# A new order of the transformer layers' round, and some steps of the scan stage moved by one

## The chip, the cores and the metric

The kernel runs on one core of a Trainium2 chip. The time is the device time of one execution in microseconds (us), as the median of several runs. Engines are named as in the profile: PE is TensorE's matmul unit (PEld its weight load), DVE VectorE, ACT ScalarE, POOL GpSimd and SP SyncE, which here issues the DMAs. All of them take their instructions in the order in which the program gives them and wait for each other through semaphores.

## What is computed

A batch of 64 images of 224 x 224 and 64 texts of 32 rows. Three parts follow each other; all in float32.

```python
# 1. a small vision transformer: 197 tokens (196 patches and a class token), 128 wide, 8 heads, 4 layers
for i in range(DEPTH):
    y = layernorm(h, ln1_w[i], ln1_b[i])
    q, k, v = qkv(y)
    attn = softmax(q @ k.T * scale)
    h = h + ((attn @ v) @ proj_w[i] + proj_b[i])
    y = gelu(layernorm(h, ln2_w[i], ln2_b[i]) @ fc1_w[i] + fc1_b[i])
    h = h + (y @ fc2_w[i] + fc2_b[i])
# 2. text rows appended (229 rows an image), a selective scan (Mamba) in both directions
h = concatenate([layernorm(h), txt], axis=1)
#   h_t = exp(delta * A) * h_(t-1) + delta * B * u,   y_t = sum over 16 states of C * h_t, gated by silu(z)
h = h + x1 * silu(z) + x2 * silu(z) + skip
# 3. two triangular linear maps with a gelu between
h = h + triu(gelu(triu(layernorm(h))))
```

## The kernel before

Channels lie on the 128 partitions, tokens along the free dimension. Two images make a unit, so there are 32 units. The program has three stages, one behind the other: the patches (about 0 to 380 us of the profile), the layers (to about 3640 us) and the scan stage with the last maps (to the end).

**Layers.** A layer of a unit is one round of `rnd`, 4 x 32 = 128 rounds in all. Every engine runs the same list of steps, `ticks` (L339 on), and takes from it what is its own. A step is a name, a unit relative to the round's own (0), an index i and a half t; so one round works on the attention of unit 0, the last steps of the unit before (-1, its projection and first map; -2, its second map) and the normalisation and q, k, v of the unit behind (1). The index i is one of 4 groups of four heads of one image. For each i:

- `scores` (PE L625, two halves of the 197 rows): q k, only to get each row's maximum; DVE reduces each half (L836, two instructions).
- `max` (DVE L841 to L847): the 2 x 4 maxima of a row are split into three bfloat16 parts, four small instructions each of which waits for the one ahead.
- `mrow` (PE L634, DVE L851): the parts are transposed on PE and copied by DVE to a row in SBUF.
- `keys` (PE L644 and L646, ACT L731, two halves): k q with the maxima added, then exp.
- `values` (PE L654, DVE L856): the weighted sums with the sums of exps; DVE spreads the latter over the rows by a shuffle.
- `norm` (ACT L736 and L738, DVE L860): one over the sum, and the product.

Beside these run the chains: `p_var`, `p_qk`, `p_res` (DVE L810 and L811, behind which POOL splits the rest into parts, L521 and L524, and SP moves them to the `stack` that `scores` reads), `p_v`, `t_proj`, `t_var`, `t_fc1`, `t_fc2`. PE and the engine behind it use fixed PSUM banks: scores two, keys two, one for values, and banks 5 to 7 for everything else, so a step waits for the one that used its bank.

**Scan stage.** A unit has 16 steps, one a state: `step` is two scans (DVE L1488, one a direction) and two products (L1496), `decay` the exps for the next step (ACT L1410), `ahead` the input two steps ahead (POOL L1160), `spread` the transfer, three steps ahead, that copies a row of B and C to all partitions (SP L1095, 916 KB; it waits for the product four steps back, and POOL for its landing), `sum` the matmuls that add up (PE L1286 and L1288). Between the steps stand the pieces of the units before and behind: `BETWEEN` gives for each of the 16 steps the pieces that come behind it, and an engine takes its own in that order. `cvd` is four ACT instructions (L1363, L1364) that the step size delta is made of, `dt` the matmul ahead of it; `sd_exp`, `sd_ln`, `sd_err` (DVE L1478), `sd_cor` and `sd3` (POOL) are its softplus; `su_...` the same for the other softplus; `f_...` are the last layernorm and the maps; `n_...` the norm of a unit to come; `store` is the two transfers of the result (SP L1076, L1077).

Of the kernel before, what the change touches and what calls it, by code (L numbers as in the profile page):

```python
# [21 lines left out]
P = 128  # L22
# [28 lines left out]
def early_fusion(nc, x, txt, conv_w, conv_b, cls_token, pos_embed, ln1_w, ln1_b, qkv_w, qkv_b,  # L51
# [25 lines left out]
    with ExitStack() as ctx:  # L77
# [260 lines left out]
        def ticks(prep, tail, old, cur=True, fold=False, sq=False):  # L338


            if tail:
                yield "keys", -1, 3, 0
                yield "values", -1, 2, 0
            if cur:
                yield "scores", 0, 0, 1
                yield "max", 0, 0, 0
# [6 lines left out]
            if tail:  # L353
                yield "keys", -1, 3, 1
            if cur:
                yield "mrow", 0, 0, 0
            if tail:
                yield "norm", -1, 2, 0
            for i in range(3):
                if i == 0 and prep:  # L360
                    yield "p_qk", 1, 0, 0
                if i == 2 and tail:
                    yield "t_var", -1, 0, 0
                if cur:
                    yield "scores", 0, i + 1, 1
                    yield "keys", 0, i, 0
                    yield "max", 0, i + 1, 0
                if i > 0 and cur:
                    yield "values", 0, i - 1, 0
                if i == 0 and tail:  # L370
                    yield "values", -1, 3, 0
                if i == 1 and tail:
                    yield "t_proj", -1, 0, 0
                if i == 2 and tail:
                    yield "t_rstd", -1, 0, 0
                if i == 2 and sq:
                    yield "p_sq", 2, 0, 0
                if i < 2 and cur:
                    yield "scores", 0, i + 2, 0
                if i == 0 and prep:  # L380
                    yield "p_res", 1, 0, 0
                if i == 0 and fold:
                    yield "fold", 0, 0, 0
                if cur:
                    yield "keys", 0, i, 1
                    yield "mrow", 0, i + 1, 0
                if i == 1 and tail:
                    yield "t_sq", -1, 0, 0
                if i > 0 and cur:
                    yield "norm", 0, i - 1, 0  # L390
                if i == 0 and tail:
                    yield "norm", -1, 3, 0
                if i == 1 and prep:
                    yield "p_v", 1, 0, 0
# [1140 lines left out]
```

## Time and profile before

| | |
|---|---|
| time, median of 3 runs | 5693.39 us (5643.81 to 5701.86) |
| the profiled execution | 5681.82 us, its span 5680.1 us |
| PE busy | 4929.2 us (87%), granted clock 0.937 of 2.4 GHz |
| DVE busy | 4366.9 us (77%) |
| ACT busy | 3699.5 us (65%) |
| POOL busy | 1829.0 us (32%) |

The shares are means over three stages with different limits, so they say little by themselves; the rows further down are taken stage by stage. In a row of instructions in order of time the columns are start, length (both us), engine, line, operation and tile, a count where several are merged, and in brackets how long the engine had stood idle ahead of it and what ended that. Matmuls overlap in these rows: what PE takes for one is the distance from its start to the start of the next.

### The profile page before, as it was taken

Reading aid. Unit: us, or ns where it says so; the run is one execution under the profiler, and the core shown is the slowest. Engines: PE = TensorE matmul, PEld = TensorE weight load, DVE = VectorE, ACT = ScalarE, POOL = GpSimd, SP = SyncE. Lnnn points to the kernel's source line nnn. Section 1 sums busy time; section 2 is a strip of 40 time slices with the busy share of each in tenths; the row PEclk is TensorE's granted clock in tenths of the full one; section 3 lists DMA queues with packets and bytes.
Section 4 is the critical chain, followed back from the end, with each engine's and each line's share of the span. In section 5 each row is a group of like instructions: output and inputs, shape, how many; then the busy total and the mean of one; then the engine's idle time right before and its main releaser. Section 6 shows DMA issues by size and latency. Waiting matters only on the chain. (4 is left out here: it accounts for less than half of the span.)

```text
span 5680.1 us, 106746 instructions
## 1 busy us (share of the span) xinstructions
PE 4929.2 (87%) x29773; PEld 2797.0 (49%) x29773; DVE 4366.9 (77%) x9915; ACT 3699.5 (65%) x6819; POOL 1829.0 (32%) x1049
## 2 busy tenths in 40 slices
PE   7989999989999989999989999678887887887886
PEld 2226666656666656666656666333333333333332
DVE  2018777778777777777778777379999999999997
ACT  4536666667666666666667666476766766766764
POOL 0001011001111001111010011067778778778775
PEclk9989999999999999999999999789999999999998
DMA  9964333333333333333333333157767667777675
GB/s 107 111 71 57 50 51 48 46 49 52 50 51 47 47 49 50 51 50 45 51 48 47 50 51 48 16 211 264 256 253 261 249 248 259 257 253 260 246 263 199
DMA packets 355958, 692.09 MB, mean 122 GB/s; under 512 B 44407, under 2 KB 290080, under 8 KB 355712
## 3 DMA queue, kind: packets, MB, share of 16 engines
q1 hardware_dynamic: 355712, 689.37, 51.7%
q8 instruction: 86, 1.41, 0.1%
q14 instruction: 160, 1.31, 0.1%
HBM read 523.03 MB, written 11.26 MB: 94 GB/s over the span
## 5 line engine op out<-in xcount | busy, mean ns | idle before, releaser
L731 ACT ACTIVATE arena<-ps 128x394 f32<-128x394 f32 (+1 forms) x2048 | 906.9, 494 | 853.2 <-PE ps L646 851.5
L1160 POOL TENSOR_TENSOR arena<-arena 128x916 f32<-128x916 f32 x512 | 1115.2, 2188 | 448.4 <-DMA arena<-rows_bc 436.1
L1488 DVE TENSOR_TENSOR_SCAN ps<-ps,arena 128x458 f32<-128x458 f32 x1024 | 1080.7, 1100 | 97.3 <-ACT ps L1410 63.8
L836 DVE TENSOR_REDUCE arena<-ps 128x2 f32<-128x394 f32 (+1 forms) x2048 | 1053.1, 553 | 10.3 <-PE ps L625 10.1
L521 POOL TENSOR_SCALAR arena<-arena 128x788 bf16<-128x788 f32 x128 | 108.4, 847 | 2840.0 <-DVE arena L811 2840.0
L1410 ACT ACTIVATE ps<-arena 128x456 f32<-128x456 f32 x1024 | 647.2, 643 | 481.5 <-DVE ps L1488 477.6
L644 PE MATMUL ps<-arena 96*128 96x197 bf16 (+1 forms) x4096 | 821.0, 255 | 127.8 <-DVE arena L851 120.7
L646 PE MATMUL ps<-arena 128*128 128x197 bf16 (+1 forms) x4096 | 816.5, 253 | 0.0
L1286 PE MATMUL ps<-arena,ident 128*128 128x458 f32 x1024 | 534.1, 605 | 292.3 <-DVE arena L1496 292.1
L1496 DVE TENSOR_TENSOR arena<-ps,arena 128x458 f32<-128x458 f32 x1024 | 589.9, 616 | 0.0
L625 PE MATMUL ps<-arena 96*128 96x197 bf16 (+1 forms) x4096 | 563.0, 256 | 21.8 <-DMA arena<-arena 8.9
L644 PEld LDWEIGHTS ps<-arena 96*128 96x128 bf16 (+1 forms) x4096 | 441.7, 108 | 224.6 <-DVE arena L851 147.5
L625 PEld LDWEIGHTS ps<-arena 96*128 96x128 bf16 (+1 forms) x4096 | 353.9, 107 | 360.8 <-issue 217.7
L1288 PE MATMUL ps<-arena,ident 128*128 128x458 f32 x1024 | 509.8, 581 | 0.0
L654 PE MATMUL ps<-arena 128*32 128x197 f32 (+1 forms) x8192 | 486.7, 357 | 4.4 <-issue 2.5
L646 PEld LDWEIGHTS ps<-arena 128*128 128x128 bf16 (+1 forms) x4096 | 441.6, 108 | 29.9 <-issue 28.4
L1286 PEld LDWEIGHTS ps<-arena,ident 128*128 128x128 f32 x1024 | 181.8, 199 | 509.0 <-DVE arena L1496 422.1
L223 PE MATMUL ps<-arena 112*128 112x392 f32 x512 | 341.6, 837 | 4.3 <-DVE h L256 2.3
L860 DVE TENSOR_TENSOR arena<-ps,arena 128x197 f32<-128x197 f32 x512 | 180.6, 353 | 186.1 <-ACT arena L738 186.0
L1288 PEld LDWEIGHTS ps<-arena,ident 128*128 128x128 f32 x1024 | 206.4, 202 | 218.1 <-issue 162.2
L654 PEld LDWEIGHTS ps<-arena 128*32 128x32 f32 (+1 forms) x8192 | 225.2, 114 | 141.9 <-issue 85.3
L237 ACT ACTIVATE arena<-arena 48x6256 f32<-48x6256 f32 x32 | 173.3, 5415 | 180.0 <-DMA arena<-in_x 180.0
(229 smaller groups left out, 7969.6 us busy)
## 6 DMA issues: line engine op xcount, KB each, us to landing
arena<-rows_bc SPq DMA_DIRECT2D x512, 916.0 KB, 4.5
arena<-arena SPq DMA_DIRECT2D x1536, 98.5 KB, 4.2
arena<-in_x SPq DMA_DIRECT2D x192, 196.0 KB, 19.0
out<-arena SPq DMA_DIRECT2D x32, 128.0 KB
rows_bc<-arena SPq DMA_DIRECT2D x64, 57.2 KB
out<-arena SPq DMA_DIRECT2D x32, 101.0 KB
arena<-in_txt SPq DMA_DIRECT2D x32, 32.0 KB, 4.0
arena<-in_L_tok_qkv_w SPq DMA_DIRECT2D x4, 192.0 KB
```

The costliest lines, as they stand in the source:

```text
L625: last = pe.matmul(ps[0:KT[t], hh // 2, (hh % 2) * NT:(hh % 2 + 1) * NT], qs[:, HG * g + hh, b * NT + t * P:b * NT + t * P + KT[t]], ks[:, ...
L644: pe.matmul(o, ks[:, HG * g + hh, b * NT + t * P:b * NT + t * P + KT[t]], qs[:, HG * g + hh, b * NT:(b + 1) * NT], start=True, stop=False)
L646: last = pe.matmul(o, msel[:, hh, 0:KT[t]], mrows[:, ap, 0:NT], start=False, stop=True)
L654: last = pe.matmul(ps[32 * hh:32 * hh + 32, 4, 0:NT], vau[par][0:KT[t_], b, t_, HG * g + hh, :], probs[0:KT[t_], ap, t_, hh, :], start=(t_ ...
L731: sc.activation(probs[0:KT[t], ap, t, 2 * j:2 * j + 2].rearrange("p b n -> p (b n)"), ps[0:KT[t], 2 + j, 0:2 * NT], ACT.Exp).then_inc(sems ...
L836: dve.tensor_reduce(negmax[0:KT[t], ap, t, 2 * j:2 * j + 2], ps[0:KT[t], j, 0:2 * NT].rearrange("p (b n) -> p b n", b=2), AX.X, ALU.max, n ...
L1160: pool.tensor_tensor(flat(inp[:, n % DEEP]), flat(du[:, par]), bcrep[:, n % RING, 0], ALU.mult).then_inc(sems["m_inp"], 1)
L1286: pe.matmul(ps[:, 4, 0:S2], ident[:, :], prod[:, n % DEEP, 0, :], start=False, stop=False)
L1288: pe.matmul(ps[:, 4, 0:S2], ident[:, :], prod[:, n % DEEP, 1, ::-1], start=False, stop=(n == NS - 1)).then_inc(sems["m_sum"], 1)
L1410: sc.activation(images(ps[:, k, 0:S2])[:, :, 1:S], images(delta[:, par, k])[:, :, 1:S], ACT.Exp, scale=amat[:, n:n + 1]).then_inc(sems["m_ ...
L1488: dve.tensor_tensor_scan(ps[:, 2 + k, 0:S2], ps[:, k, 0:S2], inp[:, n % DEEP, k], 0.0, ALU.mult, ALU.add).then_inc(sems["m_scan"], 1)
L1496: dve.tensor_tensor(prod[:, n % DEEP, k], ps[:, 2 + k, 0:S2], bcrep[:, n % RING, 1, k * S2:(k + 1) * S2], ALU.mult).then_inc(sems["m_prod" ...
```

## The change

In the layers the list of steps is written out anew, with all steps of a round in it as before. Scores run further ahead of keys: a round now begins with three half steps of scores done (the last steps of a round are both halves of `scores` i = 0 and the `max` of the next unit, where there was one half), and `mrow` and `max` move accordingly. `values` i = 2 goes from the next round's start to this round's end. `p_res` goes ahead of the shuffle and of the reduction of scores i = 2.

In the scan stage, `cvd`, `dbc`, `dbc_cp`, `sd_exp`, `sd3` and `du` go one step later, `dt` and `sd_ln` two; `f_var`, `f_rs`, `f_norm` one step earlier, `n_sq` too, and `n_norm`, `txt`, `n_txt`, `n_bias` one later. Three waits of PE follow the new order of the PSUM banks. `store` becomes two pieces, the second two steps later.

```diff
             if tail:
                 yield "keys", -1, 3, 0
-                yield "values", -1, 2, 0
             if cur:
-                yield "scores", 0, 0, 1
-                yield "max", 0, 0, 0
+                yield "mrow", 0, 0, 0
...
+            if prep:
+                yield "scores", 1, 0, 1
+            if cur:
+                yield "values", 0, 2, 0
+            if prep:
+                yield "max", 1, 0, 0
...
-            run(first, (("p_sq", 1, 0, 0), ("scores", 0, 0, 0)))
+            run(first, (("p_sq", 1, 0, 0), ("scores", 0, 0, 0), ("scores", 0, 0, 1), ("max", 0, 0, 0)))
...
-        BETWEEN = (("k_yn", "gate", "su3"),
-                   ("k_res", "f_center", "dt", "n_sq"),
-                   ("load", "cvd", "f_sq"),
-                   ("dbc", "f_var", "f_rs", "dbc_cp"),
-                   ("n_var", "sd_exp", "n_rs", "f_norm"),
-                   ("spill", "xz2", "f_1", "sd_ln", "n_norm"),
-                   ("txt", "f_gelu", "z_tanh", "tables", "sd_err"),
-                   ("z_half", "sd_cor", "sd3", "f_2", "n_txt", "n_bias"),
-                   ("f_add", "z_gate", "du"),
-                   ("f_T", "xz0"),
+        BETWEEN = (("k_yn", "gate", "su3", "n_sq"),
+                   ("k_res", "f_center"),
+                   ("load", "f_sq", "f_var", "f_rs"),
+                   ("dt", "cvd", "f_norm"),
+                   ("dbc", "dbc_cp", "n_var", "n_rs"),
+                   ("spill", "xz2", "f_1", "sd_exp"),
+                   ("n_norm", "f_gelu", "z_tanh", "tables", "sd_err"),
+                   ("txt", "z_half", "sd_ln", "sd_cor", "f_2"),
+                   ("n_txt", "n_bias", "f_add", "z_gate", "sd3"),
+                   ("f_T", "xz0", "du"),
                    ("xz1", "f_cp", "cv0"),
-                   ("k_center", "store", "cv1"),
+                   ("k_center", "store0", "cv1"),
                    ("k_sq",),
-                   ("k_var", "su_exp"),
+                   ("k_var", "su_exp", "store1"),
...
-                            done(pe, "f_rstd", shift(u, -4))
+                            done(pe, "dt_out", shift(u, -2), 1)
...
                         done(pe, "su_out", u)
+                        done(pe, "f_rstd", shift(u, -2))
...
-                        done(pe, "dt_out", u, 1)
+                        done(pe, "dt_out", u, 0)
...
-                        if real(u, 2):
-                            done(pe, "dt_out", shift(u, 2), 1)
+                        if real(u, 3):
+                            done(pe, "g_normed", shift(u, 3))
```

Where it stands on the engines. The rows are an engine's instructions in program order, with the line, the operation and the shape; register rows belong to the wait behind them. First DVE where a round of the layers ends and the next begins. Before, the last reduction of scores i = 0 (L836), the four instructions of `max`, then `p_var`'s product (L805) and `t_fc2`'s sum (L826):

```order
L836 TENSOR_REDUCE arena<-ps 69x2
L841 CAST arena<-arena 128x2x4
L326 REGISTER_ALU
L843 TENSOR_TENSOR arena<-arena 128x8
L845 CAST arena<-arena 128x2x4
L847 TENSOR_TENSOR arena<-arena 128x2x4
L326 ISA
L805 ISA
L805 TENSOR_TENSOR arena<-h,ps 128x394
L826 SCALAR_TENSOR_TENSOR h<-ps,arena,h 128x394
```

Now (the lines are 15 further down in the file: L851 is the reduction, L856 to L862 `max`, L866 the copy of `mrow`, L820 `p_var`'s product):

```order
L851 TENSOR_REDUCE arena<-ps 69x2
L871 STREAM_SHUFFLE arena<-ps 128x197
L856 CAST arena<-arena 128x2x4
L326 REGISTER_ALU
L858 TENSOR_TENSOR arena<-arena 128x8
L860 CAST arena<-arena 128x2x4
L862 TENSOR_TENSOR arena<-arena 128x2x4
L866 CAST arena<-ps 32x197
L326 ISA
L820 ISA
L820 TENSOR_TENSOR arena<-h,ps 128x394
L841 SCALAR_TENSOR_TENSOR h<-ps,arena,h 128x394
```

Between the reduction and `max` there is now the shuffle of `values` i = 2 (L871), and between `max` and `p_var`'s product the copy of `mrow` i = 0. Next DVE in the middle of a round, before: the shuffle of `values` i = 3 of the unit before (L856), the reduction of the first half of scores i = 2, `p_res` (L810 and L811), the copy of `mrow` i = 1 (L851), the product of `norm` (L860).

```order
L856 STREAM_SHUFFLE arena<-ps 128x197
L326 REGISTER_ALU
L836 TENSOR_REDUCE arena<-ps 128x2
L326 REGISTER_ALU
L836 TENSOR_REDUCE arena<-ps 128x2
L810 SCALAR_TENSOR_TENSOR arena<-ps,arena 128x394
L811 SCALAR_TENSOR_TENSOR arena<-ps,arena 128x394
L851 CAST arena<-ps 32x197
L860 TENSOR_TENSOR arena<-ps,arena 128x197
```

Now the end of `max` i = 1 is followed by `p_res` (L825 and L826), and the copy of `mrow` (L866) by the reduction (L851):

```order
L862 TENSOR_TENSOR arena<-arena 128x2x4
L825 SCALAR_TENSOR_TENSOR arena<-ps,arena 128x394
L826 SCALAR_TENSOR_TENSOR arena<-ps,arena 128x394
L871 STREAM_SHUFFLE arena<-ps 128x197
L866 CAST arena<-ps 32x197
L326 REGISTER_ALU
L851 TENSOR_REDUCE arena<-ps 128x2
L326 REGISTER_ALU
L851 TENSOR_REDUCE arena<-ps 128x2
L875 TENSOR_TENSOR arena<-ps,arena 128x197
```

The reduction, two instructions, has gone from ahead of that copy to behind it; `p_res` and the shuffle are still ahead of it. Last ACT in steps 2 and 3 of the scan stage, before: `cvd` (four rows of L1363 and L1364), `f_sq` (L1334), the two decays (L1410) of step 4, the first row of `f_rs`.

```order
L1363 ACTIVATE arena<-ps,arena 128x458
L1364 ACTIVATE arena<-ps,arena 128x458
L326 REGISTER_ALU
L1363 ACTIVATE arena<-ps,arena 128x458
L1364 ACTIVATE arena<-ps,arena 128x458
L326 ISA
L1334 ACTIVATE arena<-ps 128x458
L326 REGISTER_ALU
L1410 ACTIVATE ps<-arena 128x2x228
L326 REGISTER_ALU
L1410 ACTIVATE ps<-arena 128x2x228
L1324 ACTIVATE ps<-ps,eps_col 128x458
```

Now (17 lines further down): `f_sq` (L1351), `f_rs` (L1341, L1343), the two decays of step 4 (L1427), and then `cvd` (L1380, L1381):

```order
L1351 ACTIVATE arena<-ps 128x458
L1341 ACTIVATE ps<-ps,eps_col 128x458
L1343 ACTIVATE arena<-ps 128x458
L326 REGISTER_ALU
L1427 ACTIVATE ps<-arena 128x2x228
L326 REGISTER_ALU
L1427 ACTIVATE ps<-arena 128x2x228
L326 ISA x2
L1380 ACTIVATE arena<-ps,arena 128x458
L1381 ACTIVATE arena<-ps,arena 128x458
L326 REGISTER_ALU
L1380 ACTIVATE arena<-ps,arena 128x458
```

The decays of step 4 have gone from behind `cvd` and `f_sq` to ahead of `cvd`, and `f_rs` from behind them to ahead of them.

## Rows read from the trace of the kernel before

**Rows 1.** Windows: length, busy us (x instructions) by engine, PE clock, DMA share, GB/s

```profile
1500.00:2000.00 500.00, 464.85 (x3922) 305.35 (x3921) 388.77 (x1166) 334.95 (x719) 50.68 (x40) 0.94 0.37 48
...
4000.00:4500.00 500.00, 409.72 (x1056) 188.64 (x1055) 468.89 (x604) 343.55 (x553) 385.37 (x198) 0.94 0.70 253
```

**Rows 2.** Windows of line L611 alone (`t_fc2` on PE, four instructions a round)

```profile
1267.00:1953.00 686.00, 43.00 (x112) 21.74 (x113) 0.96 0.37 50
```

**Rows 3.** Windows of two successive rounds of the layers

```profile
2461.70:2488.60 26.90, 25.18 (x198) 16.20 (x197) 19.68 (x60) 16.89 (x37) 2.53 (x2) 0.87 0.34 45
2488.60:2512.00 23.40, 21.80 (x198) 14.57 (x197) 19.24 (x59) 16.68 (x37) 2.53 (x2) 1.00 0.40 52
```

**Rows 4.** PE in order of time, a round at full clock (start, length, ...)

```profile
2197.77 0.93 PE L577 MATMUL ps<-arena 128*128 128x394 f32 x2 [0.32 <-DVE arena L805]
...
2202.48 0.77 PE L625 MATMUL ps<-arena 96*69 96x197 bf16 x4
2204.22 0.26 PE L644 MATMUL ps<-arena 96*128 96x197 bf16 x1 [0.97 <-DVE arena L851]
...
2205.03 0.88 PE L654 MATMUL ps<-arena 128*32 128x197 f32 x16
...
2214.06 1.56 PE L606 MATMUL ps<-arena 128*128 128x394 f32 x4 [0.24 <-DVE arena L805]
...
2216.25 0.88 PE L654 MATMUL ps<-arena 128*32 128x197 f32 x16
2217.06 0.53 PE L625 MATMUL ps<-arena 96*69 96x197 bf16 x4
```

**Rows 5.** DVE in order of time, in the same round

```profile
2202.75 0.62 DVE L810 SCALAR_TENSOR_TENSOR arena<-ps,arena 128x394 f32<-128x394 f32 x1
...
2203.82 0.34 DVE L851 CAST arena<-ps 32x197 bf16<-32x197 f32 x1
...
2205.41 1.43 DVE L841 CAST arena<-arena 128x8 bf16<-128x8 f32 x1
...
2217.43 0.39 DVE L856 STREAM_SHUFFLE arena<-ps 128x197 f32<-128x197 f32 x1
2217.72 1.03 DVE L836 TENSOR_REDUCE arena<-ps 69x2 f32<-69x394 f32 x2
...
2219.49 0.17 DVE L847 TENSOR_TENSOR arena<-arena 128x8 bf16<-128x8 f32 x1
```

**Rows 6.** ACT and POOL in order of time, in the same round

```profile
2217.28 1.28 ACT L691 ACT_TABLE_LOAD   x1
...
2219.34 0.57 ACT L695 ACTIVATE ps<-ps,eps_col 128x394 f32<-128x394 f32 x1
...
2205.13 1.68 POOL L524 TENSOR_TENSOR arena<-arena 128x788 bf16<-128x788 f32 x1 [0.18 <-POOL arena L521]
```

**Rows 7.** Groups, 3900 to 5500 us: busy, mean ns | idle before, releasers

```profile
L1488 DVE TENSOR_TENSOR_SCAN ps<-ps,arena 128x458 f32<-128x458 f32 x844 | 890.6, 1100 | 81.0 <-ACT ps L1410 54.5 <-POOL arena L1160 23.5 <-issue 2.9
...
L1478 DVE SCALAR_TENSOR_TENSOR arena<-arena 128x916 f32<-128x916 f32 x52 | 91.3, 1756 | 0.0
...
L1472 DVE TENSOR_TENSOR arena<-ps,arena 128x458 f32<-128x458 f32 x27 | 17.1, 635 | 11.8 <-ACT arena L1326 11.8
```

**Rows 8.** ACT, then DVE in order of time: steps 3 and 4 of a unit

```profile
4706.72 0.64 ACT L1363 ACTIVATE arena<-ps,arena 128x458 f32<-128x458 f32 x1 [2.87 <-PE ps L1238]
...
4709.97 2.12 DVE L1488 TENSOR_TENSOR_SCAN ps<-ps,arena 128x458 f32<-128x458 f32 x2 [2.65 <-ACT ps L1410]
```

**Rows 9.** SP, POOL, DVE at steps 11 to 15 of it; all of L1478 (min/median/max)

```profile
4736.73 0.41 SPq L1076 DMA_DIRECT2D out<-arena  x1
...
4748.71 7.40 POOL L1160 TENSOR_TENSOR arena<-arena 128x916 f32<-128x916 f32 x3 [5.14 <-DMA arena<-rows_bc]
...
4751.94 2.12 DVE L1488 TENSOR_TENSOR_SCAN ps<-ps,arena 128x458 f32<-128x458 f32 x2 [2.16 <-POOL arena L1160]
...
L1478 DVE SCALAR_TENSOR_TENSOR arena<-arena x64: 1100/1104/3079, 3666.3 to 5565.1; 128x916 f32<-128x916 f32 x64
```

More of the change, by code:

```diff
@@ L353, in ticks @@
             if tail:
+                yield "norm", -1, 2, 0
                 yield "keys", -1, 3, 1
+            if prep:
+                yield "p_qk", 1, 0, 0
             if cur:
-                yield "mrow", 0, 0, 0
-            if tail:
[L358 to L394, printed above, removed]
-                if i == 2 and prep:
-                    yield "scores", 1, 0, 0
-                if i == 2 and tail:
-                    yield "t_fc1", -1, 0, 0
@@ new lines, in ticks @@
+                yield "scores", 0, 1, 1
+                yield "max", 0, 1, 0
+            if prep:
+                yield "p_res", 1, 0, 0
+            if cur:
+                yield "keys", 0, 0, 0
+            if sq:
+                yield "p_sq", 2, 0, 0
+            if tail:
+                yield "values", -1, 3, 0
+            if fold:
+                yield "fold", 0, 0, 0
+            if cur:
+                yield "mrow", 0, 1, 0
+                yield "keys", 0, 0, 1
+                yield "scores", 0, 2, 0
@@ new lines, in ticks @@
+            if tail:
+                yield "norm", -1, 3, 0
+            if cur:
+                yield "keys", 0, 1, 0
+                yield "scores", 0, 2, 1
+                yield "max", 0, 2, 0
+            if tail:
+                yield "t_proj", -1, 0, 0
+                yield "t_sq", -1, 0, 0
+            if cur:
+                yield "scores", 0, 3, 0
+                yield "keys", 0, 1, 1
+                yield "mrow", 0, 2, 0
+                yield "values", 0, 0, 0
+                yield "norm", 0, 0, 0
+                yield "scores", 0, 3, 1
+                yield "keys", 0, 2, 0
@@ new lines, in ticks @@
+            if prep:
+                yield "p_v", 1, 0, 0
+            if tail:
+                yield "t_var", -1, 0, 0
+            if cur:
+                yield "max", 0, 3, 0
+            if tail:
+                yield "t_rstd", -1, 0, 0
+            if cur:
+                yield "keys", 0, 2, 1
+                yield "values", 0, 1, 0
+            if prep:
+                yield "scores", 1, 0, 0
+            if cur:
+                yield "norm", 0, 1, 0
+                yield "mrow", 0, 3, 0
@@ L400, in layers @@
+            if tail:
+                yield "t_fc1", -1, 0, 0
+            if prep:
+                yield "scores", 1, 0, 1
+            if cur:
+                yield "values", 0, 2, 0
+            if prep:
+                yield "max", 1, 0, 0
         def layers(eng, prefetch, fold_prep, fold_tail, rnd, chain_only, run=lambda u, steps: None):
```

15 lines of the change are left out of this document (8 added, 7 removed).

## The prediction

> **What bounds it now.** I read the windows by stage first. In the layers PE is the busiest engine, 464.85 of 500 us, with DVE at 388.77; in the scan stage it is DVE, 468.89 of 500 us, with PE and POOL some way below [rows 1]. So a step moved in the layers is worth what PE stops waiting, and one moved in the scan stage what DVE stops waiting. Those two engines' waits were the next view.
>
> Layers. From 1267 to 1953 us line L611 ran 112 times, four a round: 28 rounds in 686 us, 24.5 us each [rows 2]. They are not alike: one round takes 26.9 us at a granted clock of 0.87 (part of it at 1.2 in place of 2.4 GHz), the next, with the same instructions, 23.4 us at 1.00 [rows 3]. So 1.1 us of an average round is the clock. In a round at full clock PE stands four times. The longest is at the keys of i = 1: scores that take 0.53 undisturbed take 0.77, then 0.97 us pass idle until DVE's copy of the maxima (L851); without a wait the keys would start at 2202.82, they start at 2204.22, 1.40 us late [rows 4]. DVE was in `p_res` (0.62 each, 0.53 to the next start) and in a reduction ahead of that copy [rows 5]. The other waits are 0.32 at `p_qk` and 0.24 with some 0.17 of late issue at `t_fc1` [rows 4], and I allow 0.1 for the rest. That leaves 23.4 - 1.40 - 0.32 - 0.41 - 0.1 = 21.2 us of PE's own work a round, as an estimate.
>
> Scan stage. In 1600 us there are 844 scans, 32 a unit: 26.4 units of 60.6 us. DVE's idle time ahead of scans is 54.5 us for ACT's decays and 23.5 us for POOL's inputs; ahead of `f_norm` (L1472) it is 11.8 us for ACT [rows 7]. The largest single wait, 2.65 us, is at the scan of step 4: ACT had begun `cvd` at 4706.72, because it waited for PE until then, and the decays of step 4 stand behind its four instructions and `f_sq` [rows 8].
>
> **The change in the layers, step by step.** I walk a round in the new order from the keys of i = 3 of the unit before, time 0, with the lengths of the rows.
>
> At its start: the last steps of the round ahead on PE are scores (0.35), values (0.81, from 2216.25 to 2217.06), then keys (0.81, 2204.22 to 2205.03) [rows 4], so PE reaches `mrow` of i = 0 some 1.95 us behind the start of those scores. DVE's shuffle starts 1.18 us behind the start of the values (2216.25 to 2217.43) and gives way after 0.29 [rows 4, 5]: at 0.35 + 1.18 + 0.29 = 1.82. `max` takes 0.8 (the copy behind the reduction's end at 2218.75 to 2219.66 is 0.91, of which 0.1 is the wait) [rows 5]: 2.62, and the transpose follows at about 2.67. PE waits 0.7 us there: this wait is new, since `max` stands behind a shuffle for values that PE has just done.
>
> In the middle: by the same walk ACT ends the gelu of the round ahead at 0.9; then come the table load (1.28), the exps of the keys (0.77) and `p_var`'s two instructions (0.61 from L695 to the next, and 0.48) [rows 6], so DVE begins `p_var`'s product (0.48) at about 4.1. Behind it come `t_fc2`'s sum (0.54), a reduction (0.95), a product (0.27), a reduction (1.03) and `max` (0.9): 8.6. By its own work and the first wait PE is there at 8.2: 0.4 us. Then `p_res` (1.07), the shuffle (0.28) and the copy (0.34) on DVE end at 10.3, and PE would start the keys of i = 1 at 10.0: 0.35 us. The reduction that stood ahead of that copy is out of the way; that is where most of the 1.40 goes. One wait of 0.1 follows at `t_proj`. `p_qk` has its input 0.15 us early and `t_fc1` about in time, so 0.32 and 0.41 are covered. Sum of the new waits: 0.7 + 0.4 + 0.35 + 0.1 = 1.55, a round of 21.2 + 1.55 = 22.75 us at full clock, against 23.4.
>
> The clock is the larger part and the less certain. The rows show two rounds with one order and two clocks, not why. The one long stand of PE in a round is the 1.40; the new waits are half as long at most and stand apart, with 3 us or more of work between the first and the second. I take it that the clock then stays at 2.4 GHz between layer changes: 24.5 - 22.75 = 1.75 us for 112 rounds, 196 us. With the clock as now it is 0.65 x 112 = 73 us. The remaining rounds, at the layers' changes, I leave alone but for 4 us: 200 us.
>
> What the moves might cost is hidden so: `p_res` earlier also brings POOL's split earlier, and the transfer behind it has, by the walk, some 7 us until the scores that read it. `max` of i = 2 loses a hold: its first copy takes 1.43 us and ends at 2206.84, just behind POOL's L524 at 2206.81 [rows 5, 6], where 0.17 is its length elsewhere. In the new order DVE reads PSUM while POOL splits (9.8 to 12.5), and `max` of i = 2 comes at about 12.7, 0.15 us behind POOL's end.
>
> The Trainium skill says (SBUF — State Buffer, "SBUF: two separate sides") that VectorE and GpSimd share a port pair as an exclusive lock: whoever starts first keeps it for the whole instruction. The trace agrees with that in the copy of 1.43 us, and by that rule the hold returns if the copy starts 0.15 us earlier than I work out.
>
> **The change in the scan stage.** The decays of step 4 now stand ahead of `cvd`, and no step of ACT has both `cvd` and `f_sq`. I worked ACT through steps 2 to 8 with 0.65 a decay and 0.53 an instruction of `cvd`: each pair of decays ends 0.3 us or more before its scan. So ACT's waits go: (54.5 + 11.8) / 26.4 = 2.5 us a unit [rows 7].
>
> The stores: they are issued at 4736.73, and the transfer behind them comes so late that POOL stands 5.14 us, and then DVE 2.16 us at the scan of step 15 [rows 9]. In other units the loss shows as L1478, which takes 1.10 us alone, up to 3.08 beside POOL [rows 9] and 1.756 on average, two a unit: 1.3 us a unit, with 23.5 / 26.4 = 0.9 for POOL [rows 7]. With half of the store two steps later, the transfer ahead should land some 2 us earlier. But `sd_ln` two steps later makes POOL's `sd_cor`, `sd3` and `du` late by about a step, and a scan at step 12 may then wait 0.6. Of the 2.2 I take half, 1.1; the bounds are 0 and 2.2. Sum: 3.6 us a unit, for 30 units 108 us.
>
> **Sum.** 5682 (the profiled execution) - 200 - 108 = 5374 us. The median of the runs is 11 us above that execution: 5385 us.
>
> **Rivals.**
> - *The clock stays as it is.* For it speaks that the new waits are more in number, and that in the scan stage, where PE waits for DVE at every step, it is 0.94 too [rows 1]; against it that half of the rounds now keep 1.00 with the waits as they are [rows 3]. 5385 + 200 - 77 = 5508 us.
> - *The scan stage gives it back*: POOL, held at `sd_cor`, is late with the inputs and DVE waits for POOL instead of ACT. It has 385 of 500 us of work [rows 1] and gets its rows 4 steps at most ahead. 5385 + 108 = 5493 us.
> - *The hold returns* at `max` of i = 2: up to 1.26 us, of which 0.7 lies beside PE's other work: 0.56 x 112 = 63, 5448 us.
> - *Nothing moves*: the waits come back elsewhere at their old length. Against it speaks that the reduction is out of the copy's way on DVE. 5650 to 5693 us.
> - *Slower*: `mrow` of i = 0 at the round's start. If DVE comes to the shuffle so late that the 0.7 there becomes 1.4 or more, there is a stand as long as now, and if the clock falls behind it in every round, a round takes 22.75 + 0.7 + 3.5 = 27 us: 5693 + 2.5 x 112 - 108 = 5865 us. It outweighs the scan stage from a round of 25.5 us on, 2.7 us above my walk.
>
> **How the numbers follow.** I give the forecast 0.45, the clock 0.2, the scan stage 0.13, the hold 0.07, nothing 0.08, slower 0.07. Runs of this kernel differ by about 1%, so 1% (57 us) is what a measurement can tell from no change. The first four lie more than 1% below 5693: 0.85 faster, 0.08 same, 0.07 slower. The range: with half of the new waits and the whole 2.2 of the scan stage it is 5385 - 87 - 33, about 5270; with the clock as now and half of the scan stage's gain 5508 + 54 = 5562. I take 5280 to 5570, and leave out 0.15 above and a little below.
>
> **What would show it.** In the layers: rounds near 22.8 us with a PE clock of 1.00, L644's wait for the copy down to 0.4, a new wait of 0.7 at L634 behind `max`; the 1.43 of `max`'s copy gone. In the scan stage: no wait of scans for ACT above a few us in all, units near 57 us, the transfer behind the first store landing 2 us earlier. Wrong would be: half clock in most rounds, or POOL as the releaser of most scans' waits.

## The result and the profile after

| | before | the change |
|---|---|---|
| median (least to most) | 5688.43 us (5643.81 to 5701.86) | 5410.68 us (5402.89 to 5418.08) |
| profiled execution, its span | 5681.82 us, 5680.1 us | 5402.89 us, 5401.1 us |
| granted clock of PE | 0.937 | 0.957 |

The ratio is 0.952, with a 95% interval from 0.947 to 0.957. The forecast, 5385 us, lies 26 us below, and the range holds the time. How the 278 us come about is not quite as forecast: 244 us come from the layers (first round to last), where I had put 200, and the rest, some 35 us, from the scan stage, where I had put 108.

The layers first. These are windows of the change: two successive rounds, and a stretch of the scan stage. They answer to [rows 1] and [rows 3]; columns are length, busy us and instructions of PE, PEld, DVE, ACT and POOL, the granted clock, DMA share and GB/s.

```profile
2422.12:2444.61 22.49, 21.29 (x197) 14.65 (x196) 18.13 (x58) 17.06 (x38) 2.54 (x2) 1.00 0.42 54
2444.61:2467.21 22.60, 21.28 (x197) 14.66 (x196) 18.13 (x58) 16.92 (x37) 2.53 (x2) 1.00 0.41 54
...
4000.00:4500.00 500.00, 408.73 (x1048) 185.75 (x1046) 475.08 (x610) 350.26 (x560) 379.80 (x199) 0.93 0.71 259
```

And the window of `t_fc2`'s line alone, four instructions a round, which answers to [rows 2]:

```profile
1272.41:1835.88 563.47, 37.30 (x100) 18.95 (x100) 1.00 0.41 54
```

25 rounds in 563.47 us are 22.54 us each, at full clock throughout; before, 24.5 us at 0.96. The 26.9 us rounds are gone, and any two rounds away from a change of layer are alike. First round to last the layers took 3158.8 us and take 2915.2.

Where PE waits in a round now, in order of time (start, length, engine, line, operation, and in brackets the idle time ahead and what ended it):

```profile
2315.45 0.26 PE L649 MATMUL ps<-identb,arena 128*32 128x128 bf16 x2 [0.36 <-DVE arena L862]
...
2317.21 0.26 PE L659 MATMUL ps<-arena 96*128 96x197 bf16 x1 [0.34 <-DVE arena L866]
...
2331.00 0.26 PE L649 MATMUL ps<-identb,arena 128*32 128x128 bf16 x2 [0.55 <-DVE arena L862]
```

The first two are `mrow` and `keys` of i = 1, the third `mrow` of i = 0 at the round's start. DVE in the same round, the copy of `max` i = 2 that took 1.43 us beside POOL [rows 5, 6], and POOL's split:

```profile
2319.36 0.18 DVE L856 CAST arena<-arena 128x8 bf16<-128x8 f32 x1
```

```profile
2317.84 1.68 POOL L539 TENSOR_TENSOR arena<-arena 128x788 bf16<-128x788 f32 x1 [0.18 <-POOL arena L536]
```

The copy begins 0.16 us ahead of the end of POOL's split (L539, the L524 of before), takes 0.18 and ends 0.02 us behind that end; the 1.43 us copy of before ended 0.03 us behind it. So the two still meet, but the hold costs 0.01 us.

Then the scan stage. Groups of DVE, 3650 to 5250 us (26.9 units): busy time and mean ns of one, then the idle time ahead and what ended it. They answer to [rows 7], in the same order.

```profile
L1505 DVE TENSOR_TENSOR_SCAN ps<-ps,arena 128x458 f32<-128x458 f32 x860 | 907.9, 1100 | 57.4 <-POOL arena L1176 48.2 <-ACT ps L1427 4.7 <-issue 3.9
L1495 DVE SCALAR_TENSOR_TENSOR arena<-arena 128x916 f32<-128x916 f32 x54 | 98.3, 1820 | 0.0
L1489 DVE TENSOR_TENSOR arena<-ps,arena 128x458 f32<-128x458 f32 x27 | 17.1, 632 | 15.2 <-ACT arena L1343 15.1
```

The scans' wait for ACT has gone from 54.5 to 4.7 us. Their wait for POOL has doubled, from 23.5 to 48.2; `f_norm` (now L1489) waits longer for ACT than the 11.8 us of before; and L1495, the two softplus corrections (L1478 before), still takes 1.82 us where it takes 1.10 alone. From unit to unit it is 59.35 us, 60.33 before. One more wait of DVE for ACT went, ahead of `n_norm`. In the 1600 us before it was

```profile
L1457 DVE SCALAR_TENSOR_TENSOR arena<-h,arena,ps 128x394 f32<-128x394 f32 x26 | 16.3, 625 | 11.5 <-ACT ps L1326 11.5
```

and the same line (now L1474) waits for nothing.

The stores are the two L1093 rows here, SP's issues in one unit:

```profile
4418.60 0.41 SPq L1093 DMA_DIRECT2D out<-arena  x1
4421.41 4.49 SPq L1111 DMA_DIRECT2D arena<-rows_bc  x2
4426.09 0.27 SPq L1093 DMA_DIRECT2D out<-arena  x1
4428.68 12.30 SPq L1111 DMA_DIRECT2D arena<-rows_bc  x4
```

Behind the first store, of 128 rows, the spread issued at 4421.41 lands after 4.4 us. Behind the second, of 101 rows, the issue of the spread at 4428.68 takes 3.63 us and it lands after 8.9. POOL stands for that one:

```profile
4437.72 2.15 POOL L1176 TENSOR_TENSOR arena<-arena 128x916 f32<-128x916 f32 x1 [4.86 <-DMA arena<-rows_bc]
```

So the delay of [rows 9], 5.14 us at POOL, is still there, two spreads later.

### The profile page after: what moved, and what is told of

Read it like the earlier page. It is cut to its first block and busy times, and to the rows that moved or that the text cites. A ratio compares the mean times of both kernels' runs of the same rounds, so it can differ in the third digit from the quotient of the medians.

```text
span 5401.1 us, 106946 instructions
## 1 busy us (share of the span) xinstructions
PE 4734.3 (88%) x29773; PEld 2747.0 (51%) x29773; DVE 4210.1 (78%) x9915; ACT 3728.4 (69%) x6817; POOL 1800.1 (33%) x1049
## 5 line engine op out<-in xcount | busy, mean ns | idle before, releaser
L1176 POOL TENSOR_TENSOR arena<-arena 128x916 f32<-128x916 f32 x512 | 1089.6, 2144 | 448.8 <-DMA arena<-rows_bc 386.9
L851 DVE TENSOR_REDUCE arena<-ps 128x2 f32<-128x394 f32 (+1 forms) x2048 | 1056.8, 556 | 60.0 <-PE ps L640 52.5
L1427 ACT ACTIVATE ps<-arena 128x456 f32<-128x456 f32 x1024 | 645.9, 643 | 477.3 <-DVE ps L1505 476.0
L659 PE MATMUL ps<-arena 96*128 96x197 bf16 (+1 forms) x4096 | 806.0, 252 | 46.0 <-DVE arena L866 35.7
L661 PE MATMUL ps<-arena 128*128 128x197 bf16 (+1 forms) x4096 | 801.6, 250 | 0.0
L640 PE MATMUL ps<-arena 96*128 96x197 bf16 (+1 forms) x4096 | 537.7, 252 | 7.7 <-DMA arena<-arena 5.9
L669 PE MATMUL ps<-arena 128*32 128x197 f32 (+1 forms) x8192 | 454.9, 336 | 0.9 <-ACT arena L746 0.9
L820 DVE TENSOR_TENSOR arena<-h,ps 128x394 f32<-128x394 f32 x256 | 143.7, 561 | 246.0 <-ACT ps L712 246.0
```

Of the source, the lines that this page charges most:

```text
L640: last = pe.matmul(ps[0:KT[t], hh // 2, (hh % 2) * NT:(hh % 2 + 1) * NT], qs[:, HG * g + hh, b * NT + t * P:b * NT + t * P + KT[t]], ks[:, ...
L659: pe.matmul(o, ks[:, HG * g + hh, b * NT + t * P:b * NT + t * P + KT[t]], qs[:, HG * g + hh, b * NT:(b + 1) * NT], start=True, stop=False)
L661: last = pe.matmul(o, msel[:, hh, 0:KT[t]], mrows[:, ap, 0:NT], start=False, stop=True)
L669: last = pe.matmul(ps[32 * hh:32 * hh + 32, 4, 0:NT], vau[par][0:KT[t_], b, t_, HG * g + hh, :], probs[0:KT[t_], ap, t_, hh, :], start=(t_ ...
L851: dve.tensor_reduce(negmax[0:KT[t], ap, t, 2 * j:2 * j + 2], ps[0:KT[t], j, 0:2 * NT].rearrange("p (b n) -> p b n", b=2), AX.X, ALU.max, n ...
L1176: pool.tensor_tensor(flat(inp[:, n % DEEP]), flat(du[:, par]), bcrep[:, n % RING, 0], ALU.mult).then_inc(sems["m_inp"], 1)
```

## The experiments

My theory after the traces: the layers gain in two ways, by a shorter order and by a clock that no longer falls, because the one long stand of PE is gone; the scan stage lost its ACT waits and met others that were queued right behind them (the store of 101 rows, POOL's work in steps 8 to 13, ACT's `f_rs`). The rivals stand with each experiment.

**The two parts alone.** One kernel has the change's layers (`ticks`, its first call) and the scan stage of before, the other the reverse: the list that the scan stage follows, the waits that go with it, and the split store.

> The change's order of the layers' round alone, with the scan stage of the kernel before. By the traces of before and after, the layers went from 3158.8 to 2915.2 us, first round to last: if that is the work of the layers' order, this kernel is 244 us faster than before (ratio 0.957). By the prediction's split it is 200 us faster (0.965). Rival: the scan stage's new order lets the layers end or start elsewhere (through the queues that both share), and this kernel gains under 180 us.

> The scan stage of the change alone, with the layers' order of before. The distances between units in the traces of before and after (60.3 and 59.35 us, 31 of them) ask for 30 to 35 us less than before (ratio 0.994). By the prediction's split it is 108 us (0.981). Rival: the stage's gain is only a clock that the shorter layers leave higher at its start, then nothing here (1.000).

Measured: the layers alone 5456.24 us (ratio 0.958, 0.955 to 0.962), the scan stage alone 5651.61 us (0.993, 0.990 to 0.995), beside 5693.54 us for the kernel before. That is 237 and 42 us, together 279, what the whole change brings. So the gains add up, and the forecast's 108 us for the scan stage are out. One trace alone is not enough for the scan stage: from its first scan to the end of the span the stage of before takes 1953.2, 1967.0 and 1969.8 us in three traces (the kernel before, the layers alone, and the `p_res` kernel below), that of the change 1916.7, 1919.7, 1926.9 and 1927.5 in four (the change, the two layer variants below, and the scan stage alone). The means differ by 41 us.

**Is it the long stand that the clock follows?** In the kernel before, `p_res` goes behind `mrow` of i = 1 (except in the one round at each change of layer in which `fold` needs it there):

```diff
-                if i == 0 and prep:
+                if i == 0 and prep and fold:
                     yield "p_res", 1, 0, 0
...
                     yield "mrow", 0, i + 1, 0
+                if i == 0 and prep and not fold:
+                    yield "p_res", 1, 0, 0
```

> The kernel before, with one piece of work moved in the round: p_res now lies behind the second row of maxima and not ahead of it, which takes away most of the 1.40 us for which TensorE stood at the second keys step. Theory: TensorE's falls of the granted clock in the middle of a layer follow that one long stand; without it every round away from layer changes runs at 1.00 and lasts 22.4 to 23.0 us, the layers shrink by 160 to 220 us (ratio 0.961 to 0.972). Rival: the falls come from the sum of the stands or from elsewhere in the round; then only the stand's own 0.5 to 1.0 us a round goes, 55 to 110 us (0.981 to 0.990), and rounds of 25 us stay between those of 23. Second rival: p_res lands before another wait and the round keeps its 23.4 and 25.3 us (1.000).

Measured 5558.93 us (0.976, 0.973 to 0.980), 135 us less than before, where I had expected 160 to 220. Windows of this kernel, 27 rounds and then two successive ones, and of its `t_fc2` (L613) alone:

```profile
1260.33:1892.19 631.86, 596.86 (x5293) 396.42 (x5292) 528.85 (x1567) 454.45 (x973) 68.32 (x54) 1.00 0.40 52
1260.33:1283.56 23.23, 22.03 (x198) 14.69 (x197) 19.57 (x59) 16.83 (x37) 2.53 (x2) 1.00 0.40 54
1283.56:1307.12 23.56, 22.18 (x198) 14.68 (x197) 19.67 (x60) 16.84 (x37) 2.53 (x2) 1.00 0.39 51
...
1260.33:1892.19 631.86, 40.28 (x108) 20.46 (x108) 1.00 0.40 52
```

None of the 109 rounds away from layer changes falls out of full clock. Yet a round takes 23.40 us, as long as one at full clock before (23.4 [rows 3]): the idle time at `keys` of i = 1 is gone, and another wait has taken its place, at the values behind (L656), which need the bank that the product of `norm` (L862 in this kernel) reads; on DVE that product now stands behind `p_res`:

```profile
1293.66 0.88 PE L656 MATMUL ps<-arena 128*32 128x197 f32 x16 [0.55 <-DVE arena L862]
```

So the order of the instructions won nothing and the clock won 1.1 us a round, 24.5 to 23.40. My expectation of 22.4 to 23.0 us was too low, and the theory on the clock was borne out. The totals alone would leave a rival: PE's idle time in a round fell too, from 1.60 us (the 63 rounds of before that kept the clock) to 1.30. What speaks for the one stand is the place of the fall. In the kernel before, 46 of those 109 rounds lose the clock, and every one of the 46 falls begins between 0.1 us ahead of the end of the stand at `keys` and 1.2 us behind it. Here is the round of 26.9 us [rows 3], the keys behind the stand and then windows up to and from that point:

```profile
2471.48 0.35 PE L644 MATMUL ps<-arena 96*128 96x197 bf16 x1 [0.97 <-DVE arena L851]
```

```profile
2461.70:2471.48 9.78, 8.32 (x70) 5.29 (x68) 8.23 (x26) 7.05 (x17) 0.12 (x1) 0.99 0.03 10
2471.48:2478.10 6.62, 6.62 (x34) 3.83 (x35) 4.06 (x11) 1.00 (x2) 2.41 (x2) 0.50 0.61 98
```

Up to the end of the stand the granted clock is 0.99, the upper of its two levels, and behind it 0.50, the lower.

**The reverse.** The change, with the first half of scores i = 2 put back ahead of `mrow`:

```diff
             if cur:
+                yield "scores", 0, 2, 0
                 yield "mrow", 0, 1, 0
                 yield "keys", 0, 0, 1
-                yield "scores", 0, 2, 0
```

> The change, with the first half of the third scores step put back ahead of the second row of maxima, so that the row of maxima is again behind a reduction that VectorE has to do first and the copy of the maximum comes later. Theory: a stand of about 1.4 us comes back once a round and the granted clock falls with it between layer changes: rounds of 23.5 us at 1.00 and of 25 us between them, 24.3 on average, 190 us over the change (ratio to before 0.985). Rival: the clock stays at 1.00 and only the stand itself is paid, 0.5 to 1.0 us a round, 55 to 110 us over the change (0.961 to 0.971). Second rival: the wait only moves to another step and the time is the change's (0.952).

Measured 5571.90 us (0.979, 0.975 to 0.983), 161 us over the change. Windows of 27 rounds and of two successive ones, then PE's long wait in the second of these:

```profile
1273.30:1918.85 645.55, 587.73 (x5293) 407.22 (x5292) 490.04 (x1566) 460.62 (x974) 68.32 (x54) 0.97 0.39 51
1273.30:1298.08 24.78, 22.68 (x197) 15.63 (x196) 18.18 (x58) 17.20 (x38) 2.53 (x2) 0.93 0.39 50
1298.08:1321.33 23.25, 21.09 (x198) 14.56 (x196) 18.15 (x58) 16.93 (x37) 2.53 (x2) 1.00 0.39 52
```

```profile
1306.88 0.26 PE L659 MATMUL ps<-arena 96*128 96x197 bf16 x1 [1.61 <-DVE arena L866]
```

One stand of 1.46 to 1.61 us a round, and the clock falls again in 46 of the 109 rounds: there are rounds of 24.8 and of 23.2 us, 23.91 on average in this window, 1.4 us over the change, where the longer order at full clock accounts for 0.7. All 46 falls begin between 0.3 us ahead of the end of this stand and 0.5 us behind it. Both directions say the same. Whether it is the length of the one stand alone, or it together with the shorter waits near it, no run here separates. Why some rounds with that stand fall and others keep 1.00, in one kernel, stays open.

**The wait at the round's start.** `max` of the next unit goes ahead of `values` i = 2, where the change has it behind:

```diff
-            if cur:
-                yield "values", 0, 2, 0
             if prep:
                 yield "max", 1, 0, 0
+            if cur:
+                yield "values", 0, 2, 0
```

> The change, with the maximum of the next round put ahead of the third values step and not behind it. In the trace of the change TensorE stands 0.55 us at the first row of maxima of every round, for VectorE's copy of that maximum. Theory: the copy comes some 1 us earlier, the stand goes, and the round falls from 22.55 to 22.0 us: 112 rounds by 0.5 is 56 us less than the change (ratio to before 0.942). Rival: the copy of VectorE has to wait for what the values step and its reduction put ahead of it anyway, or the values' own reduction now comes later and TensorE stands there: nothing (0.952). Second rival: the shuffle of the values is late at the end of the half unit and the round grows, by up to 0.5 us (0.961).

Measured 5402.09 us (0.950, 0.946 to 0.953): 9 us less than the change, not 56. PE's wait there is down to 0.16 and 0.34 in turns:

```profile
1407.23 0.26 PE L649 MATMUL ps<-identb,arena 128*32 128x128 bf16 x2 [0.16 <-DVE arena L862]
...
1429.76 0.26 PE L649 MATMUL ps<-identb,arena 128*32 128x128 bf16 x2 [0.34 <-DVE arena L862]
```

Counted from `t_fc2`, `p_qk` ends later than in the change, by 0.18 and 0.36 us in turns (3.90 and 4.08 for 3.72), so that PE reaches this `mrow` 0.21 us earlier in one round and 0.06 later in the next. Most of what PE wins at the one it gives back at the other. That `p_qk` is late for the product that DVE makes for it behind ACT (L820) is the likely reason, argued and not tried.

**The store of 101 rows.** It is cut in two (the counts of the semaphore that it raises follow, three transfers in place of two):

```diff
-                    n = P if part == 0 else S - P
-                    sp.dma_start(o[part * P:part * P + n], r[0:n, :, part]).then_inc(s_stored[par], 16)
+                    for lo, hi in (((0, P),) if part == 0 else ((0, 96), (96, S - P))):
+                        sp.dma_start(o[part * P + lo:part * P + hi], r[lo:hi, :, part]).then_inc(s_stored[par], 16)
```

> The change, with the second store (101 rows, of two parts for each unit) cut into one of 96 and one of 5 rows. In the trace of the change the spread of step sizes issued behind the store of 128 rows lands 4.4 us later, that behind the store of 101 rows 8.9 us later, with 3.6 us of issue. Theory: it is the number of rows, 101, which divides among the 16 DMA engines badly; with 96 and 5 the spread behind them lands after 4.5 to 5.5 us, the POOL wait of 4.9 us there goes, and each unit gains 0.5 to 1.0 us: 15 to 30 us (ratio to before 0.946 to 0.949). Rival: it is the bytes of a store that happen to lie ahead of that spread; then the spread still lands after 8 to 9 us and the time is the change's (0.952).

Measured 5389.57 us (0.948, 0.944 to 0.951), 21 us less than the change. All spreads (L1111), with the least, median and longest ns of their issue, of the change:

```profile
L1111 SPq DMA_DIRECT2D arena<-rows_bc x512: 314/320/4015, 3451.4 to 5365.1; - x171
```

and with the store cut:

```profile
L1111 SPq DMA_DIRECT2D arena<-rows_bc x512: 314/320/359, 3441.3 to 5348.7; - x171
```

In the change 30 issues, one a unit, take over 1.5 us; here none does, and the spread behind the stores of 96 and 5 rows lands after 4.3 us. It was the shape, with the same bytes. The Trainium skill (DMA: Bandwidth & Descriptors, "Why a DMA increments its semaphore by 16 and not by 1") says that a copy runs on the largest number of DMA engines, up to 16, that divides the size of the slowest dimension on both of its sides; by that rule 101 rows go through one engine, 96 through all. The trace agrees, in the last store of all, beside which nothing else moves. Here is a window of it in the change, and then one of all its stores in this kernel; the last two columns are the mean busy share of the 16 DMA engines and GB/s:

```profile
5395.00:5400.00 5.00, 0.00 (x0) 0.00 (x0) 0.00 (x0) 0.00 (x0) 0.00 (x0) 0.50 0.07 19
```

```profile
5377.60:5378.80 1.20, 0.00 (x0) 0.00 (x0) 0.00 (x0) 0.00 (x0) 0.00 (x0) 0.50 0.73 196
```

A share of 0.07 is about one engine of 16. The lines of the stores, of the change and then of this kernel (the second start is the last issue):

```profile
L1093 SPq DMA_DIRECT2D out<-arena x64: 263/358/427, 3582.2 to 5393.6; - x64
```

```profile
L1093 SPq DMA_DIRECT2D out<-arena x96: 284/346/577, 3572.3 to 5377.7; - x96
```

The span ends 7.5 us behind that issue in the change (5401.1) and 2.0 here (5379.7). DVE's groups, same window as above:

```profile
L1505 DVE TENSOR_TENSOR_SCAN ps<-ps,arena 128x458 f32<-128x458 f32 x862 | 909.8, 1100 | 47.3 <-POOL arena L1176 37.8 <-ACT ps L1427 6.4 <-issue 2.3
L1495 DVE SCALAR_TENSOR_TENSOR arena<-arena 128x916 f32<-128x916 f32 x53 | 81.0, 1529 | 0.0
L1489 DVE TENSOR_TENSOR arena<-ps,arena 128x458 f32<-128x458 f32 x27 | 17.1, 634 | 40.7 <-ACT arena L1343 40.7
```

POOL's waits and L1495 are shorter by 10 and 17 us, and `f_norm` waits 26 us longer for ACT: most of it was given back in step 3. So of the 21 us the traces place 11 in the scan stage and its end (1916.7 to 1905.2 us from the first scan to the end of the span; the other traces with the change's scan stage have 1919.7 to 1927.5), half of that in the last store; the other 10 lie ahead of it, where the two kernels are alike.

**The split by itself.** Both stores at step 11 again:

```diff
-                   ("k_center", "store0", "cv1"),
+                   ("k_center", "store0", "store1", "cv1"),
...
-                   ("k_var", "su_exp", "store1"),
+                   ("k_var", "su_exp"),
```

> The change, with both stores in one step again, as before. It measures the split by itself. The prediction gave the split about half of 2.2 us a unit, 1.1 by 30 units or 33 us: this kernel would be 33 us slower than the change (ratio to before 0.958). Rival, by the trace of the change: the second store only holds up another spread, so the split is worth nothing, within 10 us (0.950 to 0.954).

Measured 5400.32 us (0.949, 0.945 to 0.953), 10 us less than the change: the split is worth nothing. Two steps later the 101 rows delay another spread: in the change scan 3 waits 0.58 us a unit (mean of units 4 to 29), here and with the store cut it does not wait, and L1495 takes 1.41 us on average here, 1.82 in the change.

**POOL's queue.** `sd_cor` one step later, which takes POOL's wait for ACT from ahead of the inputs:

```diff
-                   ("txt", "z_half", "sd_ln", "sd_cor", "f_2"),
-                   ("n_txt", "n_bias", "f_add", "z_gate", "sd3"),
+                   ("txt", "z_half", "sd_ln", "f_2"),
+                   ("n_txt", "n_bias", "f_add", "z_gate", "sd_cor", "sd3"),
```

> The change, with POOL's sd_cor one step later, ahead of sd3. In the trace of the change POOL waits at sd_cor for ScalarE's sd_ln and then runs without a pause through steps 8 to 13, while VectorE waits for POOL's products at three scans, 1.2 to 1.8 us a unit. Theory: POOL's queue was held by that wait; without it the waits of VectorE for POOL fall by 0.7 us a unit or more: 20 to 35 us (ratio to before 0.946 to 0.949). Rival: POOL has as much work between steps 8 and 13 as it has time, so that the order changes nothing (0.950 to 0.954), or the step sizes come later to the next unit and scan 3 waits longer: up to 1 us a unit slower (0.957).

Measured 5418.55 us (0.953, 0.949 to 0.957), no gain. The scans' wait for POOL is 56.8 us, 48.2 in the change. It was not that wait, so what remained was the amount of work; `du` (2.1 us) looked like the piece with the most time to spare. It is moved in the kernel with the store of 96 and 5 rows:

```diff
-                   ("f_T", "xz0", "du"),
+                   ("f_T", "xz0"),
...
-                   ("k_sq",),
+                   ("k_sq", "du"),
```

> The kernel with the store of 96 and 5 rows, and POOL's du moved from step 9 to step 12. There POOL runs without a pause from sd_cor in step 8 to the inputs made in step 13, and VectorE waits 0.41 and 0.99 us a unit for those inputs at scans 11 and 12; POOL then idles 2.2 us in step 14. Theory: du, 2.1 us, is what makes these inputs late, not the wait ahead of sd_cor; behind them both waits go, 1.4 us by 30 units or 42 us (ratio to before 0.940). Rival: the stage is set by ScalarE or by the spreads as well, and the waits come back in another step of the same unit; then under 15 us (0.945 to 0.948). Second rival: du is now late for the inputs of the next unit, made in steps 14 and 15, and scan 0 waits: slower (0.950).

Measured 5347.27 us, 42 us less than without the move. The two were measured on different chips, though. On this one (chip 9) the kernel before takes 5643.35 us, on that of the last run below (chip 7) 5651.16, and on that of the runs above (chip 14) 5688 to 5694, so neither times nor ratios compare cleanly across them. By ratio, 0.948 and 0.948, the move would be worth nothing. For the 42 us speak the traces, 59.20 us a unit without and 57.85 with the move, 1.35 by 31 units, while the layers take nearly the same in both (2908 and 2913 us); and, on one chip, the two kernels without and with `du` moved that follow here, 5382.81 and 5337.85 us, of which 45 us the earlier `max` accounts for some 9. The scans' wait for POOL has gone from 37.8 to 11.4 us:

```profile
L1505 DVE TENSOR_TENSOR_SCAN ps<-ps,arena 128x458 f32<-128x458 f32 x882 | 930.8, 1100 | 21.2 <-POOL arena L1176 11.4 <-ACT ps L1427 7.0 <-issue 2.0
```

**ACT's wait in step 3.** From the store of 96 and 5 rows, `f_norm` one step later:

```diff
-                   ("dt", "cvd", "f_norm"),
-                   ("dbc", "dbc_cp", "n_var", "n_rs"),
+                   ("dt", "cvd"),
+                   ("dbc", "dbc_cp", "f_norm", "n_var", "n_rs"),
```

> The kernel with the store of 96 and 5 rows, and VectorE's f_norm one step later. There VectorE waits in step 3 for ScalarE's f_rs, 1.51 us a unit, where the change itself had 0.56. Theory: the wait is one for f_rs alone and is gone a step later, 1.2 to 1.5 us by 30 units, 36 to 45 us (ratio to before 0.940). Rival: what is won in step 3 is given back at scans 11 and 12 and at su_err, where VectorE meets POOL: under 15 us (0.945 to 0.948).

Measured 5382.81 us, 7 us less than the kernel with the stores alone, which ran on the other chip: a miss, and by another way than the rival's. `f_norm` waits no more; the scan behind it does, for the decays that ACT has queued behind the same `f_rs`:

```profile
L1505 DVE TENSOR_TENSOR_SCAN ps<-ps,arena 128x458 f32<-128x458 f32 x867 | 915.2, 1100 | 84.5 <-ACT ps L1427 48.4 <-POOL arena L1176 33.8 <-issue 1.9
```

**Together, and one step on.** The change with the store of 96 and 5 rows, `du`, `f_norm` and `max` moved as above, and then the same with `f_center` ahead of the first sum:

> The change with four edits together: the store of 96 and 5 rows, du three steps later, f_norm one step later, and the maximum of the next round ahead of the third values step. If the waits are apart from each other, the gains add: 21 us (stores), 42 (du), 40 (f_norm), 8 (maximum), 111 us under the change (ratio to before 0.932). If the waits come back elsewhere in the unit, the gain is half of it or less (0.941 to 0.946).

> The kernel with the four edits together, and TensorE's f_center right behind the gate, ahead of the first sum, with ScalarE's f_sq one step earlier. There scan 4 waits 1.54 us a unit for ScalarE's exponentials, which are queued behind f_rs; f_rs ends at 15.2 us of the unit, since TensorE gets to f_center at 9.9 us only, behind two sums. Theory: with f_center at 4.5 us, f_rs ends some 2 to 3 us earlier and the wait goes: 1.2 to 1.5 us by 30 units, 36 to 45 us less than the four edits (5290 to 5302 us, where these had 5338). Rival: the sums that now come later hold VectorE's products or POOL's inputs, or the wait moves to the next full stand of ScalarE, and under 15 us is won.

```diff
-                   ("k_yn", "gate", "su3", "n_sq"),
-                   ("k_res", "f_center"),
-                   ("load", "f_sq", "f_var", "f_rs"),
+                   ("k_yn", "gate", "f_center", "su3", "n_sq"),
+                   ("k_res", "f_sq"),
+                   ("load", "f_var", "f_rs"),
```

Measured 5337.85 us (0.946 of 5643.35) and 5336.26 us (0.944 of 5651.16). The four together are 73 us under the change, not 111, since `f_norm`'s share only moves. The last is a miss, 2 us, across two chips. ACT and, below, PE at the start of a unit that begins at 4332.80:

```profile
4340.88 0.55 ACT L1351 ACTIVATE arena<-ps 128x458 f32<-128x458 f32 x1 [0.31 <-PE ps L1271]
...
4346.51 0.62 ACT L1341 ACTIVATE ps<-ps,eps_col 128x458 f32<-128x458 f32 x1 [2.84 <-PE ps L1210]
...
4347.60 1.20 ACT L1427 ACTIVATE ps<-arena 128x456 f32<-128x456 f32 x2
```

```profile
4337.32 1.89 PE L1268 MATMUL ps<-arena,center 128*128 128x458 f32 x2 [5.28 <-DVE arena L1499]
...
4344.77 0.93 PE L1305 MATMUL ps<-arena,ident 128*128 128x458 f32 x2
4345.53 0.93 PE L1210 MATMUL ps<-arena,mean 128*128 128x458 f32 x2
```

`f_sq` comes early as planned, but `f_var` (L1210) stands behind both sums on PE, so `f_rs` (L1341) starts 13.7 us into the unit, where it started at 14.0. PE has 5.28 us of idle time until the gate (L1499), and behind it its first pair of matmuls takes 1.89 us, at a granted clock of 0.50 (4337.32 to 4339.50), where later ones take 0.93: I take that backlog to bound the step, which no run shows. `f_var` ahead of the second sum wasn't tried.

## Why the prediction was right, and where it was not

*The layers: right in kind, too small by 44 us.* The three waits came where the walk had them, with 0.55, 0.36 and 0.34 us for 0.7, 0.4 and 0.35 (0.62, 0.27 and 0.28 in every other round), and the 1.40 us stand and the 1.43 us hold went. A round is 22.54 us for the forecast's 22.75. Over the 109 rounds away from layer changes the gain is 1.99 us each (24.53 to 22.54): 217 us. The other 27 come from the 18 distances around layer changes and at the end, where I had allowed 4; that is the term that was sized too small.

*The clock: right, and shown by both runs.* I took it that the clock stays up once no stand is as long as 1.40 us, and gave the rival 0.2. Of those 1.99 us, 1.09 is the clock (24.53 against 23.44, the mean of the rounds of before that ran at full clock) and 0.90 the order. Moving `p_res` alone brings the clock's part without the order's; bringing one long stand back loses it again in 46 of 109 rounds, and the falls begin at the stand.

*The scan stage: the step that failed.* "So ACT's waits go ... 2.5 us a unit": they fell to 0.7 us ((4.7 + 15.1) / 26.9), nearly as promised, and with `n_norm`'s, which the rows left out, ACT's waits fell by 2.2 (from 77.8 / 26.4 = 2.9); but a unit is shorter by 1.0 us, not 3.6. I counted a wait that goes as time won, although the profile showed POOL's inputs late in the same unit [rows 7, 9]. Per unit, POOL's wait grew from 0.9 to 1.8 us (48.2 / 26.9), and L1495 stayed as long. POOL is now what most of the scans' waiting ends on, 48.2 of 57.4 us, which the prediction itself named as a sign of being wrong, and units are 59.35 us, not near 57. My sentence that `sd_ln` later "makes POOL's `sd_cor`, `sd3` and `du` late" and a scan at step 12 waits named the right scan (0.95 us a unit in the change, no wait before) and was too wide in the cause: `sd_cor`'s place is worth nothing, `du`'s some 40 us.

*The stores: the step failed as well.* "With half of the store two steps later, the transfer ahead should land some 2 us earlier": the transfer behind the first store does land early, after 4.4 us, but the halves are not alike. The 128 rows delay nothing and the 101 rows all of it, at either place. The split is worth nothing, the shape 11 to 21 us.

*The rivals.* "The scan stage gives it back" came true for some 70 of its 108 us, with the layers' excess beside it; that is why the sum is off by only 26 us. Two errors of opposite sign met in it. The hold at `max` of i = 2 did not return, but its margin was luck: the walk had the copy 0.15 us behind POOL's end, and in all 109 rounds it starts 0.16 us ahead of it. That is past the point at which the prediction had the hold return; it costs 0.01 us, as only 0.16 of POOL's split is left by then. The slower case, a stand of 1.4 us or more at `mrow` of i = 0, did not come either, but the run with such a stand at `keys` shows its mechanism to be real, in 46 of 109 rounds and not in every one, at 161 us rather than 480.

## What to carry to other kernels

A stand of PE can cost twice, by its own length and by the clock that falls after it; look at the windows of single rounds for the place where the clock falls, and break up the stand there first. Where DVE's waits in a unit stand close behind one another, a wait that is removed is worth only the distance to the next releaser: work out for each what is late next, on every engine, before adding the gains up. If the transfer behind a store is slow to issue, try the store's row count before its place.

## What was not expected of the hardware

- A store of 101 rows (101 KB) makes the next transfer on SP's queue take 3.63 us to issue and 8.9 to land; as 96 and 5 rows 0.36 and 4.3. While it runs alone, the DMA engines' busy share is 0.07, about one of 16.
- One stand of PE of about 1 us goes with the fall of the granted clock: rounds of 23.4 us, with one stand of 0.97 us idle (1.40 late), fall in 46 of 109 cases in the kernel before (to 25.3 and 26.9 us), each time within 1.2 us of the end of that stand, and in none of 109 where the longest stand is 0.55 (the kernel with `p_res` moved).
- The medians of the kernel before went from 5643 to 5694 us, single runs from 5623 to 5719; the lower medians, 5643 and 5651, are those of chips 9 and 7, the higher ones of chip 14. What moves them wasn't tried.
